# Query and key scratch with each part stored once, and stack loads that take the high part twice

**Profile.** The page is one execution under the profiler, slowest core; times in us unless marked ns, Lnnn a source line. Parts: engine busy times, 40 slices in busy tenths (PEclk is TensorE's granted clock), DMA queues, the critical chain, the costliest instruction groups (busy, mean ns, idle before and its releaser), DMA issues.

```text
span 540.8 us, 10420 instructions
## 1 busy us (share of the span) xinstructions
PE 529.0 (98%) x4176; PEld 295.2 (55%) x4176; DVE 387.0 (72%) x430; ACT 368.1 (68%) x698; POOL 158.4 (29%) x163
## 2 busy tenths in 40 slices
PE   8899999999999999999999999999999999999997
PEld 7685753333333333334343333333268988888887
DVE  5747888999999999997979999995534431121212
ACT  3557457988998998997979989989964332222222
POOL 5128520231231220032410010002736643223322
PEclk9999998999999999999999999999999999999999
DMA  6478994011712512401500600000000010010101
GB/s 222 161 227 292 248 280 165 12 53 54 138 54 65 126 56 56 95 21 47 98 15 15 138 15 17 21 13 24 19 22 3 1 39 1 2 40 0 41 0 40
DMA packets 23445, 39.67 MB, mean 73 GB/s; under 512 B 7436, under 2 KB 10124, under 8 KB 23396
## 3 DMA queue, kind: packets, MB, share of 16 engines
q1 hardware_dynamic: 21140, 32.18, 21.8%
q10 hardware_dynamic: 2256, 6.82, 4.6%
HBM read 21.58 MB, written 15.07 MB: 68 GB/s over the span
## 4 chain that ended last, share of the span: by engine, by line
PE 89%; DVE 5%; DMA 2%; ACT 2%; issue 1%; POOL 0%; ACTq 0%; DVEq 0%
PE psum L1220 31%; PE psum L1238 29%; PE psum L1341 25%; DVE nmax L1054 2%; ACT prob L916 1%; PE psum L1359 1%; PE psum L1197 1%; DVE xs L1046 1%; DMA q_st<-scr_qk 1%; PE psum L1321 1%; DMA scr_qk<-qk_parts 1%; DMA qc<-in_coef 1%; PE psum L1277 1%; PE psum L1305 0%; ACT qk_parts L833 0%
## 5 line engine op out<-in xcount | busy, mean ns | idle before, releaser
L1054 DVE TENSOR_REDUCE nmax<-psum 128x1 f32<-128x1024 f32 x256 | 309.4, 1221 | 24.5 <-PE psum L1238 24.5
L923 ACT ACTIVATE prob<-psum 128x512 f32<-128x512 f32 x456 | 246.2, 597 | 32.5 <-PE psum L1305 10.7
L1238 PE MATMUL psum<-k_st,q_st 48*128 48x512 f32 x512 | 178.3, 448 | 1.1 <-DVE nmax L1054 0.8
L1305 PE MATMUL psum<-q_st,k_st 50*128 50x512 f32 x456 | 168.0, 448 | 0.4 <-DMA q_st<-scr_max 0.4
L1341 PE MATMUL psum<-prob,v_sb 128*17 128x256 f32 (+1 forms) x1928 | 158.8, 402 | 1.9 <-ACT prob L916 1.1
L1238 PEld LDWEIGHTS psum<-k_st,q_st 48*128 48x128 f32 x512 | 73.9, 186 | 103.1 <-DVE nmax L1054 82.6
L1181 DVE TENSOR_TENSOR h_f<-psum,silu_g 128x512 f32<-128x512 f32 x32 | 22.2, 692 | 82.5 <-PE psum L1220 75.6
L1341 PEld LDWEIGHTS psum<-prob,v_sb 128*17 128x17 f32 x1928 | 32.0, 95 | 84.3 <-ACT prob L923 66.5
L971 ACT ACTIVATE silu_g<-psum 128x512 f32<-128x512 f32 x32 | 19.1, 596 | 77.6 <-PE psum L1220 77.6
L1305 PEld LDWEIGHTS psum<-q_st,k_st 50*128 50x128 f32 x456 | 69.7, 186 | 2.2 <-issue 0.9
L789 POOL TENSOR_TENSOR h_lo<-h_f,h_hi 128x512 fp32r<-128x512 f32 x32 | 41.4, 1295 | 76.3 <-ACT h_hi L946 76.3
(11 more groups left out here) (112 smaller groups left out, 560.5 us busy)
## 6 DMA issues: line engine op xcount, KB each, us to landing
scr_qk<-qk_parts SPq DMA_DIRECT2D x16, 512.0 KB, 4.0
k_st<-scr_qk SPq DMA_DIRECT2D x12, 384.0 KB, 6.6
q_st<-scr_qk SPq DMA_DIRECT2D x12, 384.0 KB, 9.0
scr_qk<-qk_parts SPq DMA_DIRECT2D x16, 256.0 KB, 5.2
f_raw<-in_ft ACTq DMA_DIRECT2D x6, 512.0 KB, 3.8
attn<-ot SPq DMA_DIRECT2D x64, 32.0 KB, 2.0
x_t<-in_xt SPq DMA_DIRECT2D x3, 512.0 KB, 3.3
out_x<-attn SPq DMA_DIRECT2D x3, 512.0 KB, 2.9
```

The costliest lines, as they stand in the source:

```text
L923: nc.scalar.activation(prob_of(s, *HEAD_ORDER[h]), e_bank("S", s, h), ACT.Exp).then_inc(e_used, 1)
L1054: nc.vector.tensor_reduce(out=nmax[:, b, e, pair, t:t + 1], in_=max_slot(item), axis=AX.XY, op=ALU.max, negate=True).then_inc(max_used, 1)
L1238: return nc.tensor.matmul(max_slot(item)[:, half, :], q_st[g % SLOTS][rows, pair, lt * P:(lt + 1) * P], k_st[g % SLOTS][rows, pair, half * ...
L1305: nc.tensor.matmul(e_bank("S", s, i), k_st[g % SLOTS][rows, pair, kt * P:(kt + 1) * P], q_st[g % SLOTS][rows, pair, half * HALF:(half + 1) ...
```

**Starting point.**

- median of 3 runs: 546.84 us (546.48 to 549.92)
- the profiled execution's own time: 542.64 us
- its span: 540.8 us
- PE (TensorE) busy: 529.0 us, 98%
- DVE (VectorE) busy: 387.0 us, 72%
- ACT (ScalarE) busy: 368.1 us, 68%
- DMA: 39.67 MB in 23445 packets
- saves of high parts: 16 of 512 KB
- saves of low parts: 16 of 256 KB
- chain that ended last: PE 89%, DVE 5%, DMA 2%, ACT 2%

**Task.**

```python
# x: (2, 1024, 256) float32; 16 heads of 16 channels
x = x + rotate(x, q_right, gate)            # quaternion rotation, linear in x
n = tc_rmsnorm(x, cond, g1, b1)
q, k, v = n @ Wq.T, n @ Wk.T, n @ Wv.T      # (2, 1024, 16 heads, 16)
p = softmax(einsum('blhd,bmhd->bhlm', q, k) / 4)
x1 = x + einsum('bhlm,bmhd->blhd', p, v).reshape(2, 1024, 256) @ Wo.T
m = tc_rmsnorm(x1, cond, g2, b2)
out = x + x1 + (silu(m @ gate_w.T) * (m @ hid_w.T)) @ out_w.T
```

**Change tried.** The scratch holds high and low once each, split by batch, so a save writes one copy. The rows of the query and key weights are put in another order on the host, so that the two pairs of a channel lie beside each other and a whole row of a stack is one stretch of the scratch. A stack's load is now one transfer for the low part and one for the high part, which reads the high rows twice. In the first stack the late query columns are loaded pair by pair too. The counts in TensorE's waits follow.

```diff
-        scr_qk = nc.dram_tensor("scr_qk", (2, D, COPIES, TOK), f32, kind="Internal").ap()
+        scr_qk = nc.dram_tensor("scr_qk", (2, 2, BATCH, D, SEQ), f32, kind="Internal").ap()
...
-            ch, tok = slice(hg * GH * DH, (hg + 1) * GH * DH), slice(b * SEQ, (b + 1) * SEQ)
-            k_rows, q_rows = (scr_qk[w, ch, :, tok].rearrange("(p e d) i t -> e (d i) p t", e=2, d=DH)
-                              for w in (1, 0))
+            ch = slice(hg * GH * DH, (hg + 1) * GH * DH)
+            (q_high, q_low), (k_high, k_low) = ([scr_qk[w, part, b, ch, :].rearrange("(e d p) t -> e d p t", e=2, d=DH)
+                                                 for part in range(2)] for w in range(2))
+            k_rows, q_rows = ((slice(0, DH), k_low), (slice(DH, PROD_ROWS), k_high)), \
+                             ((slice(0, PROD_ROWS - DH), q_high), (slice(PROD_ROWS - DH, PROD_ROWS), q_low))
...
-                portions.append((late_q_loaded, q_st, q_rows, slice(0, PAIRS), late_q))
+                portions += [(late_q_loaded, q_st, q_rows, slice(p, p + 1), late_q) for p in range(PAIRS)]
             for loaded, stack, rows, pairs, cols in portions:
                 for e in halves:
-                    eng.dma_start(stack[g % SLOTS][head_rows(e, PROD_ROWS), pairs, cols].bitcast(f32),
-                                  rows[e][:, pairs, cols]).then_inc(loaded, 16)
+                    for part, src in rows:
+                        at = slice(ROWS * e + part.start, ROWS * e + part.stop)
+                        src = src[e][:, pairs, cols].rearrange("d p t -> d (p t)") if cols == every else \
+                            src[e][:, pairs.start, cols]
+                        if part.stop - part.start > DH:
+                            src = src.unsqueeze(0).to_broadcast([COPIES - 1, *src.shape])
+                        dst = stack[g % SLOTS][at, pairs, cols].rearrange("r p t -> r (p t)")
+                        eng.dma_start(dst.bitcast(f32), src).then_inc(loaded, 16)
...
-                rows = scr_qk[j % 2, ch, :, c * CW:(c + 1) * CW]
-                high, low = (slice(1, 3), slice(0, 1)) if j % 2 else (slice(0, 2), slice(2, 3))
+                tok = slice(c % BCH * CW, (c % BCH + 1) * CW)
+                high, low = (scr_qk[j % 2, part, c // BCH, ch, tok] for part in range(2))
                 sp.wait_ge(part1_ready, n + 1)
-                sp.dma_start(rows[:, high, :], parts[:, 0:1, :].bitcast(f32).to_broadcast([P, 2, CW])
-                             ).then_inc(parts_saved[n % PARTS], 16)
+                sp.dma_start(high, parts[:, 0, :].bitcast(f32)).then_inc(parts_saved[n % PARTS], 16)
...
-                sp.dma_start(rows[:, low, :], parts[:, 1:2, :].bitcast(f32)).then_inc(parts_saved[n % PARTS], 16)
+                sp.dma_start(low, parts[:, 1, :].bitcast(f32)).then_inc(parts_saved[n % PARTS], 16)
...
-                pe.wait_ge(stack_loaded[g % SLOTS], 16 * 4 * (g // SLOTS + 1))
+                pe.wait_ge(stack_loaded[g % SLOTS], 16 * 8 * (g // SLOTS + 1))
...
-                    pe.wait_ge(first_rest_loaded, 16 * 4)
+                    pe.wait_ge(first_rest_loaded, 16 * 8)
...
-                    pe.wait_ge(late_q_loaded, 16 * 2)
+                    pe.wait_ge(late_q_loaded, 16 * 8)
...
-    wt = _np.stack([turned(w) for w in (wq, wk, wv, wo)], axis=1)
+    by_row = _np.arange(D).reshape(D // (GH * DH), PAIRS, 2, DH).transpose(0, 2, 3, 1).reshape(D)
+    wt = _np.stack([turned(w) for w in (wq[by_row], wk[by_row], wv, wo)], axis=1)
```

More of the change, by code:

```diff
@@ L42 @@
 VW = DH + 1
-Q_PARTS = (0, 0, 1)
-K_PARTS = (1, 0, 0)
-COPIES = len(K_PARTS)
+COPIES = 3
 PROD_ROWS = DH * COPIES
```

**Estimate beforehand.** It took the change to act mainly before 90 us, where TensorE's queued products, VectorE's maxima and stack loads meet. +1.5 +0.3 -0.5, about +1.3 us, on 546.84 us gave 548.1 us, range 545.3 to 551.0.

**After the run.** Run time went up by 18.7%.

The kernel after takes 645.29 us (median of 6 runs, 640.0 to 653.92) against 546.66 us before on the same chip (6 runs, 539.59 to 549.92). The ratio is 1.1866, 95% interval 1.1792 to 1.1939: 98.6 us slower. The profiled execution has a span of 638.2 us. Some executions of one kernel run at a lower granted clock and are slower; the medians here count them and the ratios leave them out, so the two don't agree to the last digit.

The account below looks back on a forecast made before the run.

Parts of the forecast that it names:

- the later stacks load the same bytes as before: Stacks after the first: loads move unchanged bytes; only two added issues in each of the next two count, 0.3 us for both.
- from 90 us on nothing waits for these transfers: From 90 us to the end: no engine waits for the stack transfers, so no time was added there.
- ScalarE late to its value copies by its issues: First stack: seven more issues, less 0.8 us, make ScalarE 2.2 us late to the value copies; 1.5 us reaches TensorE.
- the 0.7 us: Before the first maxima product: the part of ScalarE's 2.2 us delay absorbed, as value copies ended 0.77 us ahead of it.
- The seven further issues: First stack, ScalarE's queue: twelve transfers in place of five, seven more issues at 0.42 to 0.46 us, 3 us.
- A save before the first load that lands earlier: Last save before the first load: lands 0.8 us earlier than its 4.07 us, so both loading queues start that much earlier.
- The way to the other side: TensorE's slow clock near 78 to 86 us: halving that stretch returns 1.7 us, giving 545.1 us; no separate chance given.

**Why the prediction was wrong.**

**The main cause.** The kernel became 98.6 us slower (645.29 us against 546.66 us) because each load of a high part from the scratch into a stack now begins with a dimension of 2, the repeat, and so runs on two of the sixteen DMA engines. While TensorE, VectorE and ScalarE stood still, the trace has a DMA share of 0.13 (2/16 is 0.125), 50 to 52 GB/s, and two data packets under way on average. Any transfer issued behind such a load that needs those two engines too queues there. With the high part loaded in two plain transfers of 16 rows, all else as in the change, the kernel took 551.48 us. With the same number of transfers, but the high part cut by columns with the repeat kept, it took 646.13 us. With no repeat at all, but the rows of all parts taken as 2 x 8, it took 702.5 us.

The Trainium skill, "DMA: Bandwidth & Descriptors", "Rules for kernel authors", says that a leading zero-stride broadcast of c copies confines a transfer to at most c engines. The traces agree: a share of 0.13 for c = 2. The same page of the Trainium skill, "Why a DMA increments its semaphore by 16 and not by 1", says that the number of engines is the largest up to 16 that divides the slowest dimension of both access patterns. The kernel with the rows taken as 2 x 8 agrees: a share of 0.12 in its hole.

**I held that the later stacks load the same bytes as before, and so cost nothing: this step failed.** The bytes are the same, but I priced a transfer by bytes and issues and never by the engines that it is spread over. Before, a load's source began with 48 rows, 16 channels in three copies. After, a stack has 4 x 256 KB = 1 MB on two engines, which at 52 GB/s is an estimated 20 us. The price is not paid by the stack.

**I held that from 90 us on nothing waits for these transfers: this failed too.** Nothing waits for the stacks, but others stand behind them. The 8 KB of row sums, issued at 170.42 us, landed at about 194 us: half of their packets ran at once and half 20 to 22 us later. VectorE waited for such transfers 64.5 us in six waits (8.9 us before), and 93.5 us where 1.5 MB in place of 1 MB of each stack went through two engines. With plain loads for the five later stacks alone the kernel took 580.88 us, so these stacks cost 64.4 us of the loss (645.29 less 580.88).

**The save of the first maxima**, which TensorE's first softmax scores need, was not in the sum either. It took 28.91 us for 16 KB (7.1 us before); 28 of its 32 packets ran by 77.6 us and the last four at 102.1 us. The first softmax score came at 104.8 us against 75.9 us. The repeat in the three first stacks alone cost 29.4 us (580.88 us against 551.48 us with all loads plain). Not all of that is waiting: in the kernel with the repeat in these three alone, TensorE ran for 20 us behind the hole at a clock of 0.50.

**ScalarE late to its value copies by its issues: the right mechanism, mis-sized.** I forecast that ScalarE would come 2.2 us late, of which 0.7 us is absorbed. It came 44.47 - 36.17 = 8.3 us late, and the first maxima product 46.63 - 39.01 = 7.6 us, so the 0.7 us was right and the delay was not. The seven further issues were put at 3 us. ScalarE's twelve issues took 11.1 us where its five took 2.0 us, so the seven cost 9.0 us: most issues took 0.53 to 0.63 us, where those of the query loads had taken 0.45 us, and one took 3.82 us, while the loads on two engines were backed up. With 18 plain issues of about 0.47 us ScalarE came to the copies at 41.27 us, and the kernel stood 1.5% above the one before (interval 0.05% to 2.96%). With six plain issues on ScalarE and the others on SyncE the copies came at 36.41 us, and the kernel took 542.91 us against 541.06 us, a ratio of 1.0028 (0.9976 to 1.0079).

**A save before the first load that lands earlier: right.** It took 3.27 us in place of 4.07 us, the 0.8 us of the estimate. It bought nothing: with the cost of the loads and of ScalarE's issues taken away, 4.2 MB less of transfers still gave no time that could be measured.

**The way to the other side** was that a slow stretch of TensorE's clock between 78 and 86 us shortens. It did so in the kernel with plain loads and SyncE issuing: the granted clock was 1.00 there, where it had been 0.59 and 0.56 before. Yet the span was 541.2 us against 540.8 us. Part of the gain went into a wait that the kernel before doesn't have: at about 96 us TensorE stood 2.0 us for the second set of maxima. Where the rest went stays open. Nor was the kernel faster at a like clock: its six runs with a granted clock of 0.996 or more had a median of 542.3 us, and the seven such runs of the kernel before 539.6 us. In the kernel after the clock fell to 0.50, the lower level of 1.2 GHz, in holes in which TensorE had nothing to do, and its 4176 products took 547.3 us in place of 529.0 us.

**What to carry to other kernels.**

Before a transfer is merged by a repeat, or its dimensions are put in another order, write down the outermost dimension of source and destination. Where the source's was 2, the transfer stood on 2 of 16 engines in every form tried here, whatever its rows and bytes. Its price shows up in the small transfers behind it, so look for a flat DMA share near 2/16 and for 8 KB transfers that take 20 us. And a queue that belongs to a computing engine charges its issues to that engine: count them up to the next result that another engine waits for.

**What the runs showed that was not expected.**

- Loads that nobody waited for cost 64.4 us in the five later stacks. Transfers of 8 and 16 KB issued behind such loads took 24 and 29 us where the trace was looked at in detail.
- A small transfer behind such a load isn't slow as a whole: 28 of the 32 packets of the 16 KB save ran at once, and the transfer counts as landed only with the last four, 24.5 us later.
- The issue itself takes longer when the source begins with a dimension of 2: a median of 0.58 us for the query loads from SyncE's queue, with the repeat and with the 2 x 8 rows alike, against 0.42 us with plain rows. A third dimension alone doesn't do it: the loads of the kernel before had 48 rows, pairs and columns, and took a median of 0.43 us. The timeline of the kernel with plain late stacks has both kinds; its view of the query stack's tile:

```profile
L536 SPq DMA_DIRECT2D q_st<-scr_qk x36: 412/420/3648, 35.3 to 342.2; - x36
...
L533 SPq DMA_DIRECT2D q_st<-scr_qk x6: 588/594/611, 34.6 to 108.3; - x6
```

The columns after the count are the shortest, median and longest issue in ns. Line 533 is the form with the repeat (594 ns), line 536 the plain one (420 ns).
